# One-hot matrices of a graph attention layer made by two wide compares, and messages weighted four steps at a time

## The diff under test

The local node number of each edge is written once to a DRAM table of rows (`node_rows`). For each group one DMA spreads 2048 of them over all 128 partitions, into `selT`. Two compares with the partition's own number, 1024 columns each and in place, make the transposed one-hot matrices. TensorE turns these, and ScalarE's copy out of PSUM widens them to f32 at once; a bf16 `sel` is read as the upper half of each f32 word. `sel32` has three buffers instead of one. The turning of group g, which was done for g+1, is spread over two places of the loop. Messages are weighted in four instructions a group instead of sixteen.

```diff
+        node_rows = nc.dram_tensor("node_rows", [STEPS, P], BF16).ap()
...
-        sel = [area.take(G * P, BF16).rearrange("p (s n) -> p s n", s=G) for _ in range(RING)]
-        sel32 = area.take(G * P).rearrange("p (s n) -> p s n", s=G)
+        sel32 = [area.take(G * P).rearrange("p (s n) -> p s n", s=G) for _ in range(RING)]
...
-        LEAD = 6
+        LEAD = 2
...
             def load(g, r, b):
+                wait(sp, mx_picked, g - 2)
+                sp.dma_start(selT[b].rearrange("p s e -> p (s e)"),
+                             node_rows[bass.ds(g * G, G), :].rearrange("s e -> (s e)").partition_broadcast(P)
+                             ).then_inc(nodes_in[b], 16)
...
+            sel16 = [v.rearrange("p s n -> p (s n)").bitcast(BF16)[:, 1::2].rearrange("p (s n) -> p s n", s=G)
+                     for v in sel32]
...
             def turn_sel(g, b, half):
...
-                    i = nc.tensor.transpose(t_ps[:, k * P:(k + 1) * P], sel[b][:, half * (G // 2) + k, :],
+                    i = nc.tensor.transpose(t_ps[:, k * P:(k + 1) * P], selT[b][:, half * (G // 2) + k, :],
...
-                if ahead:
-                    turn_sel(g1, b1, 0)
+                    turn_sel(g, b, 0)
...
+                    if new and p == 3:
+                        turn_sel(g, b, 1)
...
-                    turn_sel(g1, b1, 1)
...
-            def keep_selT(g, b, half):
-                act.wait_ge(selT_turned, g * 2 + (half + 1))
-                nc.scalar.copy(selT[b][:, half * (G // 2):(half + 1) * (G // 2), :],
-                               t_ps[:, :].rearrange("p (s e) -> p s e", e=P)).then_inc(selT_made, 1)
+            def keep_sel(g, b, half):
+
+                wait(act, summed, (g - 2) * (G // 2))
+                act.wait_ge(sel_turned, g * 2 + (half + 1))
+                nc.scalar.copy(sel32[b][:, half * (G // 2):(half + 1) * (G // 2), :],
+                               t_ps[:, :].rearrange("p (s n) -> p s n", n=P)).then_inc(sel32_made, 1)
...
-            def build_sel(g, b, s):
-
-                nc.vector.tensor_scalar(sel[b][:, s, :], m["iota_row"][:, :],
-                                        m["dloc"][:, bass.ds(g * G + s, 1)], None, ALU.is_equal).then_inc(sel_built, 1)
+            def make_selT(g, r, b, half):
+
+                if half == 0:
+                    dve.wait_ge(nodes_in[b], r * 16 + 16)
+                rows = selT[b][:, half * (G // 2):(half + 1) * (G // 2), :]
+                nc.vector.tensor_scalar(rows, rows, m["node"][:, 0:1], None, ALU.is_equal).then_inc(selT_made, 1)
...
                 def link(ins):
                     mark(ins)
-                    build(min(1, G - built[0]))
                     settle()
...
                 if new:
                     rectify(g, 1)
+                if ahead:
+                    make_selT(g1, r1, b1, 0)
...
                 if new:
                     rectify(g, 2)
+                if ahead:
+                    make_selT(g1, r1, b1, 1)
...
-                def weight_messages(s):
-                    x3 = xg[c][:, s, 0:D].rearrange("p (h c) -> p h c", h=H)
-                    nc.vector.tensor_tensor(x3, x3, xg[c][:, s, D:W].unsqueeze(2).to_broadcast([P, H, C]),
+                def weight_messages(q):
+                    part = xg[c][:, q * Q:(q + 1) * Q, :]
+                    x4 = part[:, :, 0:D].rearrange("p s (h c) -> p s h c", h=H)
+                    nc.vector.tensor_tensor(x4, x4, part[:, :, D:W].unsqueeze(3).to_broadcast([P, Q, H, C]),
                                             ALU.mult).then_inc(messages, 1)
...
-                        if s + LEAD < G:
-                            weight_messages(s + LEAD)
+                        if s % Q == 1 and s // Q + LEAD < NQ:
+                            weight_messages(s // Q + LEAD)
...
-                    if s in (12, 14):
-                        build(min(2, G - built[0]))
-                if ahead:
-                    build(G - built[0])
```

More of the change, by code:

```diff
@@ L89, in build @@
         m["srcs"] = sb("srcs", [P, STEPS + 2 * G], I16)
-        m["dloc"] = sb("dloc", [P, STEPS], BF16)
         m["resets"] = sb("resets", [P, STEPS], BF16)
@@ L93, in build @@
         m["ident16"] = sb("ident16", [P, P], BF16)
-        m["iota_row"] = sb("iota_row", [P, P], BF16)
+        m["node"] = sb("node", [P, 1], F32)
         m["wproj"] = sb("wproj", [P, 2 * D], F32)
@@ L98, in build @@
         m["att"] = sb("att", [P, G * H + G - 1], F32)
-        WORK = 72384
+        WORK = 75904
         m["work"] = sb("work", [P, WORK // 4], F32)
-        prepare(nc, a, m, flag_rows, tile_of_step, tile_offsets)
+        prepare(nc, a, m, flag_rows, node_rows, tile_of_step, tile_offsets)
         project_input(nc, a, m, xl_table)
-        edges(nc, a, m, 1, xl_table, flag_rows, tile_offsets)
+        edges(nc, a, m, 1, xl_table, flag_rows, node_rows, tile_offsets)
         dense(nc, a, m, 1, xl_table, None)
-        edges(nc, a, m, 2, xl_table, flag_rows, tile_offsets)
+        edges(nc, a, m, 2, xl_table, flag_rows, node_rows, tile_offsets)
         dense(nc, a, m, 2, None, out)
@@ L123, in take, with prepare @@
         return v if dt == F32 else v.bitcast(dt)[:, 0:columns]
-def prepare(nc, a, m, flag_rows, tile_of_step, tile_offsets):
+def prepare(nc, a, m, flag_rows, node_rows, tile_of_step, tile_offsets):
     ctx = ExitStack()
@@ L145, in prepare @@
         chunk_idx = area.take(SB, I32)
-        iota_i = area.take(P, I32)
         tcol = area.take(P)
@@ L157, in prepare @@
         dst_f = m["sums"][:, 3 * STEPS:4 * STEPS]
-        dloc_f = m["sums"][:, 4 * STEPS:5 * STEPS]
+        nodes = m["sums"][:, 4 * STEPS:5 * STEPS].bitcast(BF16)[:, 0:STEPS]
         flags = m["sums"][:, 5 * STEPS:6 * STEPS + STEPS].bitcast(BF16)[:, 0:2 * STEPS]
@@ L179, in _ @@
                          flags.rearrange("p (k f) -> p k f", k=SB)).then_inc(flags_out, 16)
-            sp.wait_ge(flags_out, 32)
+            sp.dma_start(node_rows.rearrange("(k p) e -> p k e", p=P),
+                         nodes.rearrange("p (k e) -> p k e", k=SB)).then_inc(flags_out, 16)
+            sp.wait_ge(flags_out, 48)
         @block.gpsimd
@@ L185, in _ @@
             nc.gpsimd.iota(step_i, pattern=[[P, SB]], base=0, channel_multiplier=1).then_inc(iotas, 1)
-            nc.gpsimd.iota(iota_i, pattern=[[1, P]], base=0, channel_multiplier=0).then_inc(iotas, 1)
             nc.gpsimd.memset(m["ident"][:, :], 0.0).then_inc(ident0, 1)
@@ L210, in _ @@
             link(nc.vector.tensor_copy(m["ident16"][:, :], m["ident"][:, :]))
-            dve.wait_ge(iotas, 3)
-            link(nc.vector.tensor_copy(m["iota_row"][:, :], iota_i))
+            dve.wait_ge(iotas, 2)
             link(nc.vector.memset(m["srcs"][:, STEPS:], 0))
             link(nc.vector.tensor_copy(step_no, step_i))
+            link(nc.vector.tensor_copy(m["node"][:, :], step_no[:, 0:1]))
             link(nc.vector.tensor_copy(chunk_f, chunk_no))
@@ L246, in _ @@
                 c = slice(k * P, (k + 1) * P)
-                link(nc.vector.tensor_scalar(dloc_f[:, c], dst_f[:, c], tile_base[:, k:k + 1], None, ALU.subtract))
+                link(nc.vector.tensor_scalar(nodes[:, c], dst_f[:, c], tile_base[:, k:k + 1], None, ALU.subtract))
             d3 = dst_f.rearrange("p (k e) -> p k e", k=SB)
@@ L255, in _ @@
             nc.vector.tensor_scalar(f4[:, :, 0, :], f4[:, :, 0, :], RESET, None, ALU.mult).then_inc(tables, 1)
-            nc.vector.tensor_copy(dloc_f[:, 0:1], dloc_f[:, 0:1]).then_inc(turned, 1)
+            nc.vector.tensor_copy(src_f[:, 0:1], src_f[:, 0:1]).then_inc(turned, 1)
             for k in range(SB):
@@ L260, in _ @@
                 c = slice(k * P, (k + 1) * P)
-                link(nc.vector.tensor_copy(m["srcs"][:, c], ps[k % 2][:, 0:P]))
-                nc.vector.tensor_copy(m["dloc"][:, c], ps[k % 2][:, P:2 * P]).then_inc(turned, 1)
+                nc.vector.tensor_copy(m["srcs"][:, c], ps[k % 2][:, 0:P]).then_inc(turned, 1)
         @block.tensor
@@ L272, in _ @@
                 c = slice(k * P, (k + 1) * P)
-                nc.tensor.transpose(ps[k % 2][:, 0:P], src_f[:, c], m["ident"][:, :])
-                nc.tensor.transpose(ps[k % 2][:, P:2 * P], dloc_f[:, c], m["ident"][:, :]).then_inc(moved, 1)
+                nc.tensor.transpose(ps[k % 2][:, 0:P], src_f[:, c], m["ident"][:, :]).then_inc(moved, 1)
 def load_projection(sp, a, m, layer, sem):
@@ L397, in _, with edges @@
                     nc.scalar.copy(x3[:, tiles, 1, :], rest).then_inc(mid, 1)
-def edges(nc, a, m, layer, xl_table, flag_rows, tile_offsets):
+def edges(nc, a, m, layer, xl_table, flag_rows, node_rows, tile_offsets):
     ctx = ExitStack()
@@ L449, in edges @@
         idx_ready = sem("idx_ready")
-        sel_built, selT_turned, selT_made = sem("sel_built"), sem("selT_turned"), sem("selT_made")
+        nodes_in = [sem(f"nodes_in{b}") for b in range(RING)]
+        selT_made, sel_turned, sel32_made = sem("selT_made"), sem("sel_turned"), sem("sel32_made")
```

(54 more changed lines are left out.)

## The program it belongs to

```python
def gatv2(x, src, dst, wl, bl, wr, br, att, bias):   # N=12500, H=4, C=32
    xl = (x @ wl + bl).reshape(N, H, C)
    xr = (x @ wr + br).reshape(N, H, C)
    e = jax.nn.leaky_relu(xl[src] + xr[dst], 0.2)
    alpha = jnp.einsum('ehc,hc->eh', e, att)
    amax = jax.ops.segment_max(alpha, dst, num_segments=N)
    ex = jnp.exp(alpha - amax[dst])
    denom = jax.ops.segment_sum(ex, dst, num_segments=N)
    a = ex / (denom[dst] + 1e-16)
    msg = xl[src] * a[:, :, None]
    out = jax.ops.segment_sum(msg, dst, num_segments=N)
    return out.reshape(N, H * C) + bias
```

## The kernel as it stood

| what | us |
|---|---|
| measured time, median of 3 (5829.34 to 5830.44) | 5830.36 |
| span of the profiled execution | 5833.8 |
| TensorE (PE) busy | 4481.3 (77%) |
| TensorE weight loads (PEld) busy | 3807.4 (65%) |
| VectorE (DVE) busy | 4159.5 (71%) |
| GpSimd (POOL) busy | 3413.9 (59%) |
| ScalarE (ACT) busy | 1703.9 (29%) |

### Its profile

One profiled execution on the slowest core, in us unless ns is written; L12 is line 12 of the kernel. 1 busy time (PEld: TensorE's weight loads), 2 busy tenths in 40 slices (PEclk: granted clock), 3 DMA queues, 4 the chain that ended last, 5 costly groups with the idle time before them and its releaser, 6 DMA issues. The chain is left out here.

```text
span 5833.8 us, 149519 instructions
## 1 busy us (share of the span) xinstructions
PE 4481.3 (77%) x39753; PEld 3807.4 (65%) x39753; DVE 4159.5 (71%) x16990; ACT 1703.9 (29%) x3302; POOL 3413.9 (59%) x3476
## 2 busy tenths in 40 slices
PE   2687777777777777787867777777777777777777
PEld 1566666666666666665656666666666666666655
DVE  6677777777777777776766777767767777777778
ACT  0322223222222232232323222322222232222233
POOL 2566666666666666662447666666666666666421
PEclk9888888888888888888988889888888888888889
DMA  2211111111111111110001111111111111111111
GB/s 72 84 48 46 47 46 47 46 46 46 46 46 46 46 47 47 45 46 21 22 28 53 46 46 47 47 45 47 46 45 46 46 47 46 46 46 46 36 44 51
DMA packets 190321, 269.39 MB, mean 46 GB/s; under 512 B 73310, under 2 KB 132331, under 8 KB 189867
## 3 DMA queue, kind: packets, MB, share of 16 engines
q0 software_dynamic: 109120, 226.45, 13.6%
q1 hardware_dynamic: 80748, 38.94, 2.4%
HBM read 244.96 MB, written 20.14 MB: 45 GB/s over the span
## 5 line engine op out<-in xcount | busy, mean ns | idle before, releaser
L510 POOL DMA_INDIRECT work<-xl_table,work x3328 | 3192.8, 959 | 1738.1 <-issue 883.8
L564 PE MATMUL e_o<-work 128*128 128x132 f32 x6656 | 1242.5, 344 | 607.3 <-DVE work L805 602.3
L564 PEld LDWEIGHTS e_o<-work 128*128 128x128 f32 x6656 | 1070.6, 242 | 732.6 <-DVE sums L799 517.2
L813 DVE TENSOR_TENSOR sums<-sums,e_o 128x132 f32 x3328 | 966.6, 290 | 507.1 <-PE e_o L564 466.1
L542 PE MATMUL e_z<-work,xr 128*128 128x128 bf16 x9984 | 1162.7, 228 | 0.1
L551 PE MATMUL e_scores<-work,att 128*64 128x128 f32 x6656 | 1109.6, 319 | 2.6 <-DVE work L719 1.4
L652 ACT ACTIVATE work<-e_z 128x512 f32<-128x512 f32 x832 | 494.2, 594 | 1870.9 <-PE e_z L542 1839.9
L542 PEld LDWEIGHTS e_z<-work,xr 128*128 x9984 | 931.7, 101 | 122.9 <-issue 1.1
L540 PE MATMUL e_z<-ident,work 128*128 128x128 f32 x3328 | 967.6, 291 | 6.8 <-ACT work L645 3.6
L551 PEld LDWEIGHTS e_scores<-work,att 128*64 128x64 f32 x6656 | 876.1, 161 | 118.1 <-issue 53.9
L713 DVE TENSOR_SCALAR work<-iota_row,dloc 128x128 bf16<-128x128 bf16 x3328 | 863.3, 277 | 10.9 <-issue 8.3
(11 more groups left out here) (127 smaller groups left out, 3965.6 us busy)
## 6 DMA issues: line engine op xcount, KB each, us to landing
work<-xl_table,work POOLq DMA_INDIRECT x3328, 2.5
work<-flag_rows SPq DMA_DIRECT2D x1040, 8.0 KB
work<-in_xT SPq DMA_DIRECT2D x14, 448.0 KB, 3.5
xl_table<-work POOLq DMA_DIRECT2D x14, 448.0 KB, 4.0
xl_table<-work SPq DMA_DIRECT2D x14, 448.0 KB, 3.0
work<-in_x SPq DMA_DIRECT2D x14, 448.0 KB, 4.6
out<-work SPq DMA_DIRECT2D x14, 448.0 KB, 3.2
work<-tile_offsets SPq DMA_DIRECT2D x208, 0.1 KB
```

The lines of the kernel that those rows point to most:

```text
L510: nc.gpsimd.indirect_dma_start(out=xg[b][:, s, 0:D], out_offset=None, in_=xl_table, in_offset=bass.IndirectOffsetOnAxis(ap=idx[b][:, s:s + ...
L564: i = nc.tensor.matmul(o_ps[(b * (G // 2) + p) % 3][:, (s % 2) * W:(s % 2 + 1) * W], sel32[:, s, :], xg[b][:, s, :], start=True, stop=True)
L813: nc.vector.tensor_tensor(to, to, o_ps[(c * (G // 2) + s // 2) % 3][:, (s % 2) * W:(s % 2 + 1) * W], ALU.add).then_inc(folded, 1)
```

## Forecast, written ahead of the run

VectorE and TensorE hand work to each other, neither full. Per group, -1.6 + 0.3 + 0.15 + 0.6 = about -0.55 us, 208 times: -115 us, giving 5715 us, range 5570 to 5870.

## Timing with the edit

About level: a run takes 0.21% more time than it did.

The changed kernel takes 5843.91 us (median of 14 runs, 5837.23 to 5854.86) against 5830.4 us for the kernel before, run beside it. The ratio is 1.0021, with a 95% interval of 1.0012 to 1.003: slower by about 12 us, where 115 us less were forecast.

A forecast was written before the change was run, and what follows sets the result against it.

The forecast's parts named there:

- What bounds the kernel: Whole edge group, 23.8 us: no engine is full; VectorE and TensorE hand work to each other.
- The compares cost 1.6 us a group: VectorE's group: removing sixteen compares of 277 ns, 4.4 us of records, saves 1.6 us a group.
- a bare link of the chain: Dependent VectorE instructions L748 to L751: 0.3 to 0.35 us each without compares, about 1.35 us together instead of 1.96.
- The twelve among the links: Compares between VectorE's dependent links, partly hiding a wait: 0.6 us saved at L748 to L751, 0.8 us in the other nine.
- the end of the folds: Four more compares, where TensorE mostly sets the pace: removing them saves 0.2 us.
- A wide compare of 2-byte data takes about 0.4 us, mostly hidden: Two added VectorE compares of 1024 columns: likelier 0.4 us each, 0.3 us exposed together.
- the way to the other side: Wide compares at one column a cycle, 1.3 us each, 1.6 exposed: group 0.75 us longer, 5985 us; slower overall: 0.21.
- The wide messages delay the first weighing by 0.15 us: Start of weighing: four-step messages take some 0.65 us, so the first two reach waiting TensorE about 0.15 us later.
- The turning among the weighings costs 0.6 us a group: Second half of turning, 0.62 us, moves from TensorE's waiting stretch into the weighing it paces: +0.6 us a group.
- The spread rows cost nothing: DMA spread of node rows: they have most of a group to land; no cost was counted.

## Review

### Why the prediction was wrong

The forecast was 5715 us, 115 us less, and the measured outcome is 5844 us, 12 us more. The main cause: taking all sixteen compares out of VectorE's group was worth only 134 us (the kernel before without them took 5703.71 us), where the forecast counted 1.6 us a group, some 330 us; and three things that the change brought in took about as much back as the 134. Each was undone alone in the changed kernel: TensorE's turning of the second half among the weighings, left out, gave 66 us (5780.9 us); the wide messages, made single again, gave 44 us (5804.49 us); the DMA spread, left out, gave 25 us (5820.73 us). That these add to 135 us is in part chance. The granted clock of TensorE moved with every one of these edits (from 0.853, the median of the changed kernel's runs, to 0.847, 0.841 and 0.858), so the effects are not independent, and no run isolates the two wide compares.

- *What bounds the kernel.* Right: VectorE and TensorE hand work to each other, and neither is full. The changed kernel spends 218 us less of VectorE's time and is no faster.
- *The compares cost 1.6 us a group.* Wrong, and the step that failed. The prediction took a bare link of the chain for 0.3 to 0.35 us and the compare between links for the rest. Bare, the four links take 0.53, 0.32, 0.53 and 0.50 us, 1.88 us in all against 1.96 with three compares among them. Leaving out all sixteen was worth 0.64 us a group. The twelve among the links, counted at 1.4 us, shortened the way from the first link to the first weighing by 0.27 us (first layer); the rest came at the end of the folds, 0.34 us where 0.2 was counted. Without the compares fewer groups were weighed wholly at full clock (7 of 206, against 26; that is, with a mean granted clock of 0.97 or more from the first weighing matmul to the turning of the last scores). Allowing for that, an estimate from the means of that weighing stretch in the trace gives the compares about 0.8 us, still half of what was counted. Three compares, with records of 277 ns on average, placed between these four dependent instructions, lengthened them by 0.08 us together.
- *A wide compare of 2-byte data takes about 0.4 us, mostly hidden.* About right: 490 ns. Both stand in the stretch from the first link to the first weighted message, which takes 10.70 us, and 10.61 us in the kernel before without its compares. The Trainium skill's page "VectorE: DVE Perf Modes", section "Side-by-side: where the cycles go for N=2048 bf16", gives 693 ns for 2048 such columns at four a cycle; by its constants 1024 columns are an estimate of 430 ns. The trace's 490 ns agrees with four a cycle roughly. The measured 490 ns also rule out the way to the other side that the prediction named, 1.3 us for each compare.
- *The wide messages delay the first weighing by 0.15 us.* The delay in the traces is 0.13 us (0.77 to 0.90), so this size was right. But it is not what the wide messages cost: making them single again gave 44 us, 0.21 us a group, of which the earlier first weighing is 0.05 us. Most of it lies between the last scores and the next group's first link (1.41 to 1.18 us), where the prediction saw no cost.
- *The turning among the weighings costs 0.6 us a group.* Right that it lies on the path, and near in size where TensorE runs at half clock for part of the weighing: left out, the weighing stretch of those groups fell from 11.29 to 10.72 us on average; in the groups at full clock it fell only from 8.95 to 8.86 us. The whole gave 66 us, 0.32 us a group; fewer groups were then weighed wholly at full clock (13 of 206, against 28), which took part of it back. The prediction saw only the turning's length and not where it came from. Moved into TensorE's wait ahead of the first weighing it gave 276 us (5574.62 us), and with the turning kept where it is and eight useless transposes added in that wait, the kernel took 5590.6 us, 255 us less. So TensorE's clock decides far more than the turning.
- *The spread rows cost nothing.* They land 3.8 us after their issue, and no wait names them, yet leaving them out gave 25 us. It is not the issue of gathers, 969 ns without them and 973 with them. In the trace without them the weighing takes as long at either level of the clock, and more groups are at the upper one (40 of 206, against 28); why is open.

In the weighing the clock was no worse after the change than before: 26 of 206 groups were weighed wholly at full clock before, 28 after. Over the whole execution it fell from 0.866 to 0.853 (medians of the runs), and what that cost no run shows. But the clock of the weighing is where most was left to be won. In the first layer, 20 of the changed kernel's 91 groups had the full granted clock (2.4 GHz) all through the weighing stretch and took 8.95 us for it; the other 71 ran some of it at 0.50 (1.2 GHz) and took 11.35 us. With transposes added in the wait it was 62 of 95, with the same 8.95 us at full clock: the mean of the stretch fell by 1.11 us, 231 us over 208 groups, of the 255 us gained. The Trainium skill's page "TensorE: Matmul & The Clock Gate", section "HAM oscillation — how this bites in real kernels", describes a kernel whose matmul bursts begin at half clock again after each wait; this trace agrees in part, with 8 matmuls in the first 2 us of a weighing that began at 0.50 against 16 in one that began at 1.00; 20 of the changed kernel's 91 groups did not lose the clock in the weighing.

### What to carry to other kernels

Before you count an instruction that fills a gap between dependent ones as a saving, look at how long the dependent ones take where nothing is between them, or leave the filler out and time that. Read the granted clock of the stretch that a TensorE wait leads into: work moved from a wait into a paced stretch is paid there, and the same work put into the wait can be worth more than its own length (here 0.61 us of transposes made a group 1.2 us shorter). A saving and three small costs that cancel look like a change that does nothing; undo the parts one at a time, and read the granted clock of each such run before you add the parts up.

### What the runs showed of the hardware

- Adding eight transposes of 0.61 us to each group of TensorE, whose result nobody uses, made the kernel 4.3% faster. In the changed kernel the 28 groups weighed wholly at full clock came behind waits of 2.23 to 2.31 us, and 121 of the other 178 behind waits of 2.75 us or more. With the transposes added, 107 groups had waited 2.75 us or more, and 61 of them were still weighed wholly at full clock. So the length of the last wait does not decide alone; what else does, no run shows.
- GpSimd's issue of a gather took 958 and 959 ns in the kernels that weigh messages in instructions of 284 to 287 ns, and 969 to 974 ns in those with instructions of 686 to 688 ns, whether the 512 KB spread ran or not. The Trainium skill's page "SBUF — State Buffer", section "SBUF: two separate sides", has a VectorE instruction with two SBUF inputs take ports that it shares with GpSimd, against a GpSimd instruction that reads SBUF, for its whole length where it starts first. The numbers fit this, but no run shows that it is the mechanism.
